# Transformer block on one core: the FFN's rounding constant is made later in VectorE's step

**Trace summary.** The page is one execution under the profiler, slowest core; times in us unless marked ns, Lnnn a source line. Parts: engine busy times, 40 slices in busy tenths (PEclk is TensorE's granted clock), DMA queues, the critical chain, the costliest instruction groups (busy, mean ns, idle before and its releaser), DMA issues.

```text
span 1179.5 us, 27065 instructions
## 1 busy us (share of the span) xinstructions
PE 1137.4 (96%) x7456; PEld 1015.8 (86%) x7456; DVE 1010.4 (86%) x2814; ACT 938.4 (80%) x3398; POOL 739.8 (63%) x938
## 2 busy tenths in 40 slices
PE   5789999999999999999999999999999999999997
PEld 4568888898888899999888899999988888988896
DVE  4899988878999978787899997888689999899983
ACT  5677888878888878977888887887788887788873
POOL 4788877767776645654666664665566665565641
PEclk9899999999999999999999999999999999999999
DMA  3663434544232142443322142253422213222111
GB/s 114 204 219 124 173 120 147 179 126 148 91 106 93 63 153 69 146 138 108 109 73 99 31 140 82 91 156 105 126 72 79 93 63 99 90 64 72 42 39 36
DMA packets 79361, 126.27 MB, mean 107 GB/s; under 512 B 5840, under 2 KB 49872, under 8 KB 74352
## 3 DMA queue, kind: packets, MB, share of 16 engines
q1 hardware_dynamic: 78176, 122.31, 31.8%
q10 hardware_dynamic: 816, 1.57, 0.4%
q0 software_dynamic: 224, 0.66, 0.3%
HBM read 87.82 MB, written 36.70 MB: 106 GB/s over the span
## 4 chain that ended last, share of the span: by engine, by line
PE 82%; DVE 10%; issue 3%; ACT 3%; DMA 1%; POOL 0%; DVEq 0%; SPq 0%; ACTq 0%
PE bank_t L677 10%; PE bank_o L548 6%; PE bank_o L546 6%; PE bank_o L547 6%; PE bank_q L546 5%; PE bank_s L546 5%; PE bank_s L548 5%; PE bank_s L547 5%; PE bank_q L548 5%; PE bank_q L547 5%; PE bank_y L714 5%; PE bank_y L716 4%; PE bank_y L715 4%; PE bank_q L635 4%; PE bank_o L594 2%
## 5 line engine op out<-in xcount | busy, mean ns | idle before, releaser
L1456 POOL TENSOR_SCALAR probs<-probs,inv_sum 128x256 f32<-128x256 f32 (+3 forms) x512 | 285.1, 567 | 224.4 <-DVE inv_sum L889 224.3
L880 DVE CUSTOM_DVE_ANT_0 probs<-bank_s,maskf,q_scale 128x256 f32<-128x256 f32 (+3 forms) x512 | 277.5, 542 | 30.0 <-PE bank_s L659 29.0
L896 DVE TENSOR_TENSOR pT_lo<-bank_t,pT_hi 128x384 fp32r<-128x384 f32 (+2 forms) x512 | 231.6, 453 | 74.8 <-ACT pT_hi L1253 74.6
L1238 ACT ACTIVATE probs<-probs,exp_bias 128x256 f32<-128x256 f32 (+3 forms) x512 | 284.1, 559 | 5.0 <-DVE exp_bias L880 4.1
L1253 ACT ACTIVATE pT_hi<-bank_t 128x384 fp32r<-128x384 f32 (+2 forms) x512 | 208.8, 408 | 56.8 <-PE bank_t L677 56.7
L677 PE MATMUL bank_t<-idf,probs 128*128 128x128 f32 x1280 | 223.3, 273 | 3.6 <-POOL probs L1456 1.8
L1439 POOL TENSOR_TENSOR rope_a<-rope_a,rope_b 128x512 f32<-128x512 f32 x128 | 164.8, 1288 | 52.8 <-DVE rope_b L815 52.4
L1426 POOL TENSOR_TENSOR q_scale<-q_meansq,neg_half 128x4 f32<-128x4 f32 x128 | 131.0, 1023 | 64.8 <-DVE q_meansq L845 63.7
L714 PE MATMUL bank_y<-wo_sb,oT_hi 128*128 128x256 f32 x512 | 158.7, 310 | 4.0 <-DVE oT_lo L903 3.7
L677 PEld LDWEIGHTS bank_t<-idf,probs 128*128 128x128 f32 x1280 | 154.1, 140 | 7.2 <-issue 4.0
L546 PE MATMUL bank_s<-kt_ring,q_hi 128*128 128x256 f32 (+2 forms) x384 | 150.5, 392 | 1.3 <-DVE exp_bias L880 1.2
(11 more groups left out here) (212 smaller groups left out, 2917.2 us busy)
## 6 DMA issues: line engine op xcount, KB each, us to landing
wq_sb<-wq_split SPq DMA_DIRECT2D x24, 1024.0 KB, 5.2
wo_sb<-wo_split SPq DMA_DIRECT2D x96, 256.0 KB, 2.7
wq_split<-wq_sb SPq DMA_DIRECT2D x8, 1024.0 KB, 5.7
wo_split<-wo_sb SPq DMA_DIRECT2D x32, 256.0 KB, 2.2
kt_ring<-kt_split SPq DMA_DIRECT2D x15, 512.0 KB, 3.4
wkv<-wkv_split SPq DMA_DIRECT2D x6, 1024.0 KB, 5.9
v_cur<-v_split SPq DMA_DIRECT2D x15, 384.0 KB, 2.9
wo_raw<-in_wo SPq DMA_DIRECT2D x32, 128.0 KB, 2.5
```

What stands on the lines that cost most here:

```text
L880: dve.tensor_tensor_reduce(probs[:, r, tri(i)], bank_s[i % 2][:, 0:w], maskf[:, S - w:S], scale=q_scale[:, q % 2, i, n % 4:n % 4 + 1], sca ...
L896: dve.tensor_tensor(p_blocks(pT_lo, r, i, w), bank_t[i % 2][:, 0:w * P].rearrange("p (j t) -> p j t", t=P), p_blocks(pT_hi, r, i, w).bitca ...
L1238: act.activation(p, p, ACT.Exp, bias=exp_bias[:, n % 2, i:i + 1], scale=-1.0, accum_out=row_sum[:, n % 2, i:i + 1]).then_inc(exp_done[i], 1)
L1456: pool.tensor_scalar(p, p, inv_sum[:, n % 2, i:i + 1], 1.0, ALU.mult, ALU.mult).then_inc(probs_ready[i], 1)
```

**Timings so far.**

| | before |
|---|---|
| median of 3 runs | 1180.57 us |
| profiled execution, own time | 1181.34 us |
| profiled execution, span | 1179.5 us |
| mean granted TensorE clock | 0.995 |
| TensorE busy | 1137.4 us (96%) |
| VectorE busy | 1010.4 us (86%) |
| ScalarE busy | 938.4 us (80%) |
| GpSimd busy | 739.8 us (63%) |

**Task.**

```python
def _qdot(x, w, out_dtype=BF16):
    return jnp.dot(x.astype(E4M3), w.astype(E4M3), preferred_element_type=out_dtype)
...
q = _rms_norm((hidden_states @ Wq).reshape(b, s, NH, HD), q_norm_w)
k = _rms_norm((hidden_states @ Wk).reshape(b, s, NKV, HD), k_norm_w)
v = (hidden_states @ Wv).reshape(b, s, NKV, HD)
q, k = _apply_rope(q, k, cos, sin)
scores = einsum('bhqd,bhkd->bhqk', q, k) * scaling      # causal mask, softmax
out = einsum('bhqk,bhkd->bhqd', attn, v) @ Wo
...
ff_gate = _qdot(x, w_gating[0])
ff1 = _qdot(x, w_gating[1])
activations = jax.nn.gelu(ff_gate) * ff1
outputs = _qdot(activations, w_linear)
...
xn = _layernorm(x)
x = x + attn(xn) + ffn(xn)
```

**Modification.** The call that makes the rounding constant, act_second(t - 3, 0), moves within VectorE's step: from behind the first pT_low and the second part of the layer norm to behind the third masked pass and the second pT_low. Its instruction, operands and semaphores stay the same, and the addition that reads the constant now follows it directly, except in the steps that prepare FFN weights.

```diff
@@ -1095,7 +1095,6 @@
                 act_first_at(t - 3, 2)
                 pT_low(t - 1, 0)
                 layernorm(t + 3, 1)
-                act_second_at(t - 3, 0)
                 wf_exponent_at(t)
                 k_mean_square_at(t - 1)
                 centre_at(t + 1, 0)
@@ -1107,6 +1106,7 @@
                 centre_at(t + 1, 1)
                 masked_min(t, 2)
                 pT_low(t - 1, 1)
+                act_second_at(t - 3, 0)
                 wf_magic_at(t)
                 act_second_at(t - 3, 1)
                 act_first_at(t - 2, 0)
```

**Effect.** Run time stayed within half a per cent, down by 0.33%.

The kernel takes 1176.66 us (median of 6 runs, 1175.78 to 1177.61) against 1180.94 us for the kernel before beside it. The ratio is 0.9967 with a 95% interval of 0.9957 to 0.9977: 4.3 us or 0.36% faster, inside the predicted range, with a gain of about 60% of the 7 us forecast.

What follows compares the result with a forecast made beforehand. The prediction took TensorE to bound the kernel where the change acts, with a hole before the query projection. It summed 24 steps at 0.3 us, about 7 us, to 1173.5 us, between 1169 and 1179.

Steps and rivals of the forecast that it cites:

- TensorE bounds the stretch, and the hole is in front of the query projection: FFN stretches: TensorE matmuls almost without a hole; query projection starts 0.59 us after three transposes, normally 0.24, losing 0.35 us.
- The hole comes from q_lo, which was held up by the constant: Query projection waits for q_lo, begun on VectorE only at 632.91 because the constant held it 1.14 us from 631.78.
- The constant is slow because GpSimd multiplies the gate's argument beside it: On VectorE, constant's median 1133 ns against shortest 276, while GpSimd runs the gate argument's tensor_tensor, 631.60 to 632.77.
- In its new place it takes about 0.3 us, and the query rotation comes no later: Behind second pT_lo, GpSimd's instruction should be over, constant about 0.3 us; even if slow, query rotation no later than before.
- the case for the other side: Constant stays 1.1 us before query rotation; TensorE held 0.3 us beyond the gain in some 20 steps: 1184 us; slower 0.05.
- Moving it lets q_lo end 1.1 us earlier and clears the hole: With q_lo ahead of the constant on VectorE, q_lo ends about 1.1 us earlier, clearing the 0.35 us hole on TensorE.
- The sum, 24 steps at 0.3 us, 7 us: Of 32 constant uses, at least half slow; 24 taken with a hole at 0.3 us each, about 7 us gained.

**Why the prediction was right in direction and too large in size.**

The kernel took 1176.66 us instead of 1180.94. The main cause of these 4.3 us: in 19 steps the rounding constant's own execution, some 0.2 us, no longer lies between the end of a wait for GpSimd and q_lo, the subtraction on VectorE that TensorE's query projection waits for. The wait itself, which made the constant about 0.85 us longer than its work needs, stayed; the next instruction behind it, the mean square of q, took it over. The time lies in the forecast range because that was wide; no term of the forecast stood for a wait that stays.

- **TensorE bounds the stretch, and the hole is in front of the query projection.** Right. In 19 of the 32 steps with a constant the query projection started 0.58 us or more after the three transposes of probabilities ahead of it on TensorE, where 0.24 us is undisturbed; what all such intervals had above 0.25 us, the holes, made 7.84 us before. The prediction took 24 steps at 0.3 us, about 7 us, so it had the size of the holes nearly right.
- **The hole comes from q_lo, which was held up by the constant.** Right in the step it read: q_lo started at 632.91, and the constant held VectorE from 631.78 to 632.92. In two of the 19 steps the constant was fast already (0.28 us), as the exponent mask ahead of it had met the multiplication; there too the change took 0.20 and 0.21 us off the interval (0.70 to 0.50 and 0.71 to 0.50), the constant's own time.
- **The constant is slow because GpSimd multiplies the gate's argument beside it.** Right, and shown for most steps: with that multiplication cut from 1.17 to 0.30 us (448 of its 512 columns left out) and the order left alone, the constant took 0.25 to 0.29 us in its old place in 28 of 32 steps, and the kernel 1173.36 us instead of 1180.46. In the other four it runs beside another GpSimd instruction and stayed at 0.58 or 0.59 us.
- **In its new place it takes about 0.3 us, and the query rotation comes no later.** Right: 275 to 285 ns in all 32, and in the step read the query rotation started 2.26 us behind the three transposes (632.41 to 634.67) instead of 2.38 (633.14 to 635.52). So the case for the other side, a constant that stays slow in front of the rotation, did not arise. Its price of 1184 us does not come out of its own figures either: 20 steps, each 0.3 us above what the hole gave back, make 1186.6 over 1180.57.
- **Moving it lets q_lo end 1.1 us earlier and clears the hole.** This step failed. The prediction took the time as the constant's own, to be carried off with it. It was a wait for another engine, and the next instruction, the mean square of q (128x4 elements, 0.16 us in the median), met the same multiplication: 18 of its uses now take 1.01 or 1.02 us, and its sum rose by 18.9 us while the constant's fell by 19.5. Measured from VectorE's first subtraction on transposed probabilities in the step, q_lo came 1.13 us behind instead of 1.32: 0.19 us were saved instead of 1.1, and the interval in front of the projection went from 0.59 to 0.40 us instead of 0.24.
- **The sum, 24 steps at 0.3 us, 7 us.** Too large by both factors: some 0.2 us in each of 19 steps came back. Over all steps 3.85 us of holes went, and the two profiled executions differ by 3.8 us.

Two orders show the exchange. With the mean square put in front of the constant at its old place, the constant fell to 0.28 us, the mean square rose to 1.01 us, and the time stayed at 1180.67 us (ratio 1.0000, 0.9991 to 1.0010): a fast constant by itself is worth nothing. With the mean square put behind q_lo in the changed kernel, the projection followed its transposes after 0.24 us, the holes fell from 3.99 to 1.49 us, and the time was 1174.66 us.

The Trainium skill has this in "SBUF — State Buffer", section "Who interferes with whom": VectorE and GpSimd share a pair of SBUF ports, a `tensor_scalar` can be among the VectorE operations that need it, and whichever issues second "fully blocks" until the first is done. The traces agree: GpSimd's multiplication, which began 0.18 us ahead, kept its length of about 1.17 us, and the mean square, which took 1.01 us instead of 0.16, ended 0.02 us behind its end (632.07 and 632.05).

**What to carry to other kernels.**

When an instruction's median is several times its shortest duration at the same shape, see what the other engines do beside it before pricing its move: a duration that ends, use after use, where another engine's instruction ends points to a wait (a shorter version of that other instruction can show it), and such a wait was not carried off with the instruction here. Ask which instruction behind it would meet the same neighbour next, and put those that are not hurt, and that another engine waits for, in front: with q_lo in front of the mean square, the kernel took 1174.66 us. Compare the sums of all instructions of the engine before and after; when the engine's busy time does not fall although one instruction became three times faster, the sums show where the time went.

**What the runs showed of the hardware.**

- An instruction of 128x4 elements on VectorE took 1.01 us instead of its median 0.16 beside a GpSimd instruction of 128x512: the loss is set by what is left of the other one, not by its own size. With the mean square behind q_lo it started 0.39 us before the multiplication's end (631.30 against 630.52 + 1.17) and took 0.42 us.
- It is not the constant or the mean square alone. In the four traces with the full multiplication 127 TENSOR_SCALAR instructions of VectorE, of five lines of the kernel, began while it ran, and each ended 0.02 to 0.22 us behind its end. Nor is it this multiplication alone: the mean square that took 1.23 us ended 0.02 us behind a GpSimd instruction that rounds a weight.
- The trace counts this wait as busy time of VectorE, with no idle time and no releaser shown (1010.4 us busy before and 1010.2 after), so in the list of waits the query projection is shown waiting for q_lo, and what held q_lo is not shown.
- Subtractions that read PSUM were not slowed beside the same GpSimd instruction: in the same four traces 52 uses of q_lo began while it ran and took 0.67 to 0.69 us, as elsewhere.
